# An attention and whitening kernel on one core: the rest of Phi formed on GpSimd and moved by a transfer, and one block of transposes put ahead of one block of products

### What is the reference?

```python
theta = einsum('bhwc,cd->bhwd', x, w_theta).reshape(B, N, 32)
phi   = maxpool2x2(einsum('bhwc,cd->bhwd', x, w_phi)).reshape(B, M, 32)
attn  = softmax(einsum('bnd,bmd->bnm', theta, phi), axis=-1)
g     = maxpool2x2(einsum('bhwc,cd->bhwd', x, w_g)).reshape(B, M, 128)
y     = sigma * (einsum('bnm,bmd->bnd', attn, g) @ w_out) + x
# then over all 65536 positions of all images, C = 256:
f     = (y as C x 65536) - mean
cov   = (1 - 1e-3) * (f @ f.T) / (n - 1) + 1e-3 * I
out   = gamma * (inverse(cholesky(cov)) @ f) + beta
```

### Which lines change?

`phi_lo` is taken out of VectorE's program and put into GpSimd's, at the same step, ahead of `split_x` of that step; it writes a tile `phi_rest` of its own (rows 0 to 31), and SyncE moves it two steps later to rows 64 to 95 of `phi`. The first chunk of an image waits for these transfers. `dump`, the unused output of the sum of exponentials, has one buffer where it had two. In the second stage the transposes of tile 1 come ahead of the product of tile 0, behind a wait for `bias`.

```diff
+        phi_rest = sb("phi_rest", [DA, 2, P], F32R)
...
-        dump = sb("dump", [P, 2, M], mybir.dt.bfloat16)
+        dump = sb("dump", [P, M], mybir.dt.bfloat16)
...
                     def exp_sum(k):
                         t, j = divmod(CHUNK0 + k, NC)
                         act.wait_ge(s_max, k + 1)
-                        if k >= 2:
-                            act.wait_ge(s_z, k - 1)
-                        act.activation(dump[:, k % 2, :], half_of("chunk", k), ACT.Exp,
+                        if k >= 1:
+                            act.wait_ge(s_z, k)
+                        act.activation(dump[:, :], half_of("chunk", k), ACT.Exp,
...
+                    def phi_rest_rows(k):
+                        buf, place = which(k)
+                        cols = slice(place * P, (place + 1) * P)
+                        sp.wait_ge(s_philo, k + 1)
+                        sp.dma_start(phi[2 * DA:3 * DA, buf, cols].bitcast(F32),
+                                     phi_rest[:, k % 2, :].bitcast(F32)).then_inc(s_prest[k % 2], 16)
...
                         if k is not None:
                             third_theta(k)
                             second_phi(k)
+                        k = projected(q, STACK_STEPS, 3)
+                        if k is not None:
+                            phi_rest_rows(k)
...
                             pe.wait_ge(s_copied[image % 2], 32 * TILES * ((image + 1) // 2))
-                            pe.wait_ge(s_philo, done)
+                            pe.wait_ge(s_prest[0], 8 * done)
+                            pe.wait_ge(s_prest[1], 8 * done)
...
-                    def phi_lo(k):
-                        buf, place = which(k)
-                        dve.wait_ge(s_phihi, k + 1)
-                        cols = slice(place * P, (place + 1) * P)
-                        dve.tensor_tensor(phi[2 * DA:3 * DA, buf, cols], phi_pool[:, k % 2, :],
-                                          phi[0:DA, buf, cols].bitcast(F32), ALU.subtract).then_inc(s_philo, 1)
...
-                        k = projected(q, STACK_STEPS, 1)
-                        if k is not None:
-                            phi_lo(k)
...
+                    def phi_lo(k):
+                        buf, place = which(k)
+                        pool.wait_ge(s_phihi, k + 1)
+                        if k >= 2:
+                            pool.wait_ge(s_prest[k % 2], 16 * (k // 2))
+                        cols = slice(place * P, (place + 1) * P)
+                        pool.tensor_tensor(phi_rest[:, k % 2, :], phi_pool[:, k % 2, :],
+                                           phi[0:DA, buf, cols].bitcast(F32), ALU.subtract).then_inc(s_philo, 1)
...
                             split_y(t - 2)
+                        k = projected(q, STACK_STEPS, 1)
+                        if k is not None:
+                            phi_lo(k)
                         k = projected(q, XHI_STEPS, 1)
...
             for k in range(SLOTS):
                 if first and first_ready and k < 2:
                     if k == 1:
+                        pe.wait_ge(s_free, 1)
+                        turn(n, 1)
                         product(n, 0, first)
-                        turn(n, 1)
                     continue
```

More of the change, by code:

```diff
@@ L151, in attention_whitening_kernel @@
         s_sum = sem("s_sum")
+        s_prest = [sem("s_prest0"), sem("s_prest1")]
         s_copied = [sem("s_copied0"), sem("s_copied1")]
@@ L343, in exp_sum @@
                     act.wait_ge(o_max, k + 1)
-                    if k >= 2:
-                        act.wait_ge(o_z, k - 1)
-                    act.activation(dump[:, k % 2, :], areas[k], ACT.Exp,
+                    if k >= 1:
+                        act.wait_ge(o_z, k)
+                    act.activation(dump[:, :], areas[k], ACT.Exp,
                                    bias=neg_max[:, t % TURNS, j:j + 1].bitcast(F32),
@@ L638, in _ @@
                         sp.wait_ge(s_copied[k], 32 * TILES * len(range(2 - k, GROUP, 2)))
+                        sp.wait_ge(s_prest[k], 8 * TILES * (GROUP - 1))
                     white.sync(sp)
@@ L1483, in attention_whitening_kernel @@
         OUTS = len(out_sb)
-        white_sems = (w_turn, w_hi, w_lo, sem("w_mm"), sem("w_outa"), sem("w_outv"), [sem(f"w_st{k}") for k in range(OUTS)])
+        white_sems = (w_turn, w_hi, w_lo, sem("w_mm"), sem("w_outa"), sem("w_outv"), [sem(f"w_st{k}") for k in range(OUTS)], f_bias)
         white = whitening(nc, 0, landed, white_sems, yN, outT, y_slots, out_sb, stored(), ps_scores, ps_st, ps_oy, ident,
@@ L1673, in whitening @@
     first_ready = turn == 0
-    s_turn, s_hi, s_lo, s_mm, s_outa, s_outv, s_st = sems
+    s_turn, s_hi, s_lo, s_mm, s_outa, s_outv, s_st, s_free = sems
     turned = [ps_scores[:, k, :].rearrange("p (a n) -> p a n", a=2) for k in range(2)]
```

### Where does the old version spend its time?

The page is one execution under the profiler, slowest core; times in us unless marked ns, Lnnn a source line. Parts: engine busy times, 40 slices in busy tenths (PEclk is TensorE's granted clock), DMA queues, the critical chain, the costliest instruction groups (busy, mean ns, idle before and its releaser), DMA issues.

```text
span 2544.4 us, 36029 instructions
## 1 busy us (share of the span) xinstructions
PE 2476.2 (97%) x10828; PEld 1807.8 (71%) x10828; DVE 1884.8 (74%) x2458; ACT 1780.8 (70%) x3077; POOL 1464.3 (58%) x1160
## 2 busy tenths in 40 slices
PE   8999999999999999999999999999999999999998
PEld 4676767676767676776767676767676677888886
DVE  6877787878777787878787878787878655666665
ACT  5777777777777777777777777777777761555554
POOL 3566666666767676666676767666666662111111
PEclk9999999999999999999999999999999999999999
DMA  4445545455555464645464645555545445999994
GB/s 139 123 121 146 129 131 137 123 141 135 137 131 145 120 153 113 155 115 148 122 154 119 157 119 144 127 130 132 144 118 133 112 114 198 347 356 354 357 356 186
DMA packets 198232, 414.71 MB, mean 163 GB/s; under 512 B 91696, under 2 KB 95920, under 8 KB 198064
## 3 DMA queue, kind: packets, MB, share of 16 engines
q1 hardware_dynamic: 160800, 278.94, 36.2%
q0 software_dynamic: 36720, 133.71, 21.2%
q10 hardware_dynamic: 544, 0.07, 0.0%
HBM read 201.72 MB, written 134.22 MB: 132 GB/s over the span
## 4 chain that ended last, share of the span: by engine, by line
PE 90%; DVE 4%; issue 3%; DMA 1%; ACT 1%; SPq 0%; DVEq 0%; ACTq 0%; POOL 0%; POOLq 0%
PE ps_oy L776 20%; PE ps_scores L704 9%; PE ps_st L743 9%; PE ps_scores L495 5%; PE ps_scores L1711 4%; PE ps_scores L496 4%; PE ps_oy L766 3%; PE ps_oy L767 3%; PE ps_oy L772 3%; PE ps_oy L791 2%; PE ps_oy L792 2%; PE ps_oy L793 2%; PE ps_scores L683 2%; PE ps_scores L682 2%; PE ps_scores L673 2%
## 5 line engine op out<-in xcount | busy, mean ns | idle before, releaser
L879 ACT ACTIVATE dump<-ps_scores,neg_max 128x1024 bf16<-128x1024 f32 x503 | 560.3, 1114 | 293.9 <-DVE neg_max L1010 291.9
L887 ACT ACTIVATE e_val<-ps_st 128x512 f32<-128x512 f32 x1024 | 592.6, 596 | 224.0 <-PE ps_st L743 219.8
L1161 POOL TENSOR_TENSOR e_lo<-e_val,e_hi 128x512 fp32r<-128x512 f32 x384 | 521.4, 1358 | 354.1 <-ACT e_hi L896 333.6
L1010 DVE TENSOR_REDUCE neg_max<-ps_scores 128x1 fp32r<-128x1024 f32 x503 | 613.1, 1221 | 114.6 <-PE ps_scores L704 111.2
L776 PE MATMUL ps_oy<-e_val,g_val 128*128 128x512 f32 x1280 | 660.4, 597 | 0.0
L743 PE MATMUL ps_st<-theta,phi 97*128 97x512 f32 x1024 | 487.9, 477 | 4.3 <-ACT e_val L887 2.2
L704 PE MATMUL ps_scores<-phi,theta 96*128 96x512 f32 x1006 | 411.6, 491 | 38.4 <-ACT dump L879 36.6
L1173 POOL TENSOR_TENSOR y_split<-y_val,y_split 128x1024 fp32r<-128x1024 f32 x127 | 323.2, 2545 | 196.5 <-DVE y_split L1068 196.5
L704 PEld LDWEIGHTS ps_scores<-phi,theta 96*128 96x128 f32 x1006 | 188.3, 192 | 200.0 <-issue 129.4
L1143 POOL TENSOR_TENSOR x_lo<-x_raw,x_hi 128x1024 fp32r<-128x1024 f32 x118 | 288.3, 2444 | 14.3 <-ACT x_hi L848 14.3
L1060 DVE SCALAR_TENSOR_TENSOR y_val<-ps_oy,recip,x_nat 128x256 f32<-128x256 f32 x512 | 223.5, 478 | 76.5 <-PE ps_oy L793 74.0
(11 more groups left out here) (232 smaller groups left out, 4714.2 us busy)
## 6 DMA issues: line engine op xcount, KB each, us to landing
x_nat<-in_xN SPq DMA_DIRECT2D x128, 512.0 KB, 5.4
y_spill<-y_val SPq DMA_DIRECT2D x127, 512.0 KB, 3.0
y_sum<-y_val POOLq DMA_DIRECT2D x127, 512.0 KB, 6.0
x_raw<-in_xT SPq DMA_DIRECT2D x120, 512.0 KB, 3.9
theta<-y_spill SPq DMA_DIRECT2D x64, 512.0 KB, 6.3
y_split<-y_spill SPq DMA_DIRECT2D x64, 512.0 KB, 6.4
out<-y_val POOLq DMA_DIRECT2D x64, 512.0 KB, 6.0
out<-x_nat POOLq DMA_DIRECT2D x64, 512.0 KB, 6.0
```

The costliest lines, as they stand in the source:

```text
L879: act.activation(dump[:, k % 2, :], half_of("chunk", k), ACT.Exp, bias=neg_max[:, t % TURNS, j:j + 1].bitcast(F32), accum_out=total[:, t % ...
L887: act.activation(e_val[:, q % RING, :], ps_st[:, q % 2, :], ACT.Exp).then_inc(s_e, 1)
L1010: dve.tensor_reduce(neg_max[:, t % TURNS, j:j + 1], half_of("chunk", k), AX.X, ALU.max, negate=True).then_inc(s_max, 1)
L1161: pool.tensor_tensor(e_lo[:, splits(q) % SPLIT_RING, :], e_val[:, q % RING, :], e_hi[:, splits(q) % SPLIT_RING, :].bitcast(F32), ALU.subtr ...
```

### How fast was the old version?

| | us |
|---|---|
| device time, median of 3 runs (lowest, highest) | 2542.37 (2540.82, 2543.91) |
| the profiled execution: its own time | 2546.3 |
| the profiled execution: span of the trace | 2544.4 |
| PE busy (share of the span) | 2476.2 (97%) |
| DVE busy | 1884.8 (74%) |
| ACT busy | 1780.8 (70%) |
| POOL busy | 1464.3 (58%) |
| `phi_lo` on DVE (L993), 120 times: one, min / median / max | 0.282 / 0.922 / 2.389 |
| transfer phi<-phi (16 KB) issued at 1844.43, step 44 of an image: to landing | 1.8 |
| first chunk of the next image in that image (step 46): start on PE | 1848.45 |

### What was expected?

TensorE, busy 97% of the span, was taken to bound both stages. 2542.4 - 35 (waits per image) - 3 (second stage) = 2504 us; likeliest 2506, range 2498 to 2525 us.

### Faster or slower?

The kernel needs nearly the same time, 0.37% less.

The changed kernel took 2532.67 us (median of 9 runs, 2529.18 to 2538.12) against 2542.37 us (9 runs, 2539.07 to 2547.04): a ratio of 0.9963, 95% interval 0.9951 to 0.9975. The forecast was 2506 us with 2498 to 2525. The gain is 9.7 us where 36 were forecast. The profiled execution took 2529.4 us (span 2527.5), 17 us less than that of before. It is one of the fastest runs, and its first load also landed 2.2 us earlier (first product at 9.34 us against 11.52), so the pair of traces shows more than the medians.

A forecast was written before the change was run, and what follows sets the result against it.

The forecast's parts named there:

- The small subtraction of Phi's rest on VectorE causes the wait of 2.4 us; without it the maximum comes 2.37 us earlier: First stage, once per image: the subtraction beside GpSimd's split of x takes 2.37 us, delaying residual, row maximum and TensorE's chunk.
- The residual isn't stretched in turn: First stage: condition for the maximum's 2.37 us, that the residual, which reads PSUM, isn't lengthened once the subtraction is gone.
- What is added is some 0.4 us on GpSimd, 120 times, and a transfer: Cost of the moved subtraction: some 0.4 us each on GpSimd, estimated from its 1.36 us for 512 columns, plus a transfer.
- its later splits and the transfers as the risks: Slower side: transfers landing 3 to 4 us after issue and GpSimd's later splits holding up attend: 2550 us; slower 0.05.
- the gain of 35 us: First stage: all but about 0.1 us of each wait before a chunk goes, fifteen times 2.35 us.
- The last transfer of an image lands 0.9 us ahead of the chunk: End of each image: with a transfer of 1.8 us the rest lands near 1847.5, the chunk starts at 1848.45; no new wait.
- The second stage gains 3 us: Start of second stage: tile 1 is turned during VectorE's last split; second product starts near 2157.1 instead of 2160.38.

### Why was the prediction wrong?

**The main cause.** The change took away one wait of TensorE per image (15 times, 36.6 us in all) and made another of the same size (15 times, 38.1 us). VectorE's subtraction for the rest of theta at step 31 of an image took 0.68 us before and 5.77 us after, since GpSimd's new subtraction for Phi now runs ahead of its split of y. The rest of theta starts inside it and lasts until GpSimd's split of y and split of x are done. The sum of moments behind it comes 2.7 us later, the half of `ps_scores` that the next projection needs comes free as much later, and TensorE waits 2.5 us. With GpSimd's new subtraction put behind its split of y in that one place of the changed kernel, and nothing else touched, the rest of theta took 0.68 us, both waits were absent, and the kernel took 2480.85 us against 2545.58 us for the kernel before.

**"The small subtraction of Phi's rest on VectorE causes the wait of 2.4 us; without it the maximum comes 2.37 us earlier": right.** In the changed kernel that wait is gone, and the maximum starts 2.6 us after its step's chunk where it started 5.33 us after it, 2.73 us earlier (0.32 us of it because the rest of theta ahead of it took less). With the subtraction left out of the kernel before and nothing put in its place, the time fell by 52 us (2490.97 against 2543.31 us) and no other wait of that size came up.

**"The residual isn't stretched in turn": right.** Its two instructions took 0.88 us beside GpSimd's split of x.

**"What is added is some 0.4 us on GpSimd, 120 times, and a transfer": the step that failed.** The length was about right (0.45 us in the median, 0.65 us in the mean). But it was counted as GpSimd's time alone, with its later splits and the transfers as the risks, and the gain of 35 us was kept whole. What it does to VectorE was left out, although the forecast had itself explained 2.37 us of VectorE by an operation of GpSimd beside it. Moving work from one to the other shifts where each one's operations start against the other's. A start of theta's rest 0.06 us ahead of GpSimd's split cost 0.68 us, a start 0.61 us inside GpSimd's subtraction 5.77 us. Every place where VectorE computes the rest of theta, one SBUF tile minus another, had to be looked up beside GpSimd's new order: eight per image, and one of them gave back about 2.5 us of TensorE's time, 15 times.

The Trainium skill, "SBUF — State Buffer", section "SBUF: two separate sides", says that VectorE with two SBUF inputs and a GpSimd operation that reads SBUF take a shared pair of ports as an exclusive lock: the first to start holds it for its instruction, the other is fully blocked. By that, both long durations are VectorE blocked; no run here looks at the ports themselves. The traces agree: the subtractions from two SBUF tiles were the long ones (2.37, 5.77 us), while the residual, with one operand in PSUM, never took more than 0.486 us in 512 instructions before. The traces add that an operation that waits can miss its turn: the 5.77 us go past the ends of GpSimd's new subtraction and of its split of y, and through its split of x.

**"The last transfer of an image lands 0.9 us ahead of the chunk": right.** After the change the last one, issued at 1829.00 us, landed after 1.7 us (1.8 us were forecast), 1.5 us ahead of its chunk at 1832.18 us. All 120 took 3.5 us in the median to land, but TensorE never waited for one. With the transfers kept and only GpSimd's subtraction left out the kernel took 2489.31 us, so the transfers and SyncE's queue cost nothing that shows.

**"The second stage gains 3 us": mis-sized, 1.1 us in the trace after.** From the bias to the second product it was 8.69 us before and 7.56 us after. The forecast had put the eight transposes that go ahead into VectorE's shadow, at no cost to the first product. What that is worth hung on TensorE's clock. In the trace after the granted clock stood at 0.50 (1.2 GHz) from 0.5 us ahead of the bias on: the transposes took 1.93 us, and the first product started 3.15 us after the bias instead of 1.34 us. In the changed kernel without GpSimd's subtraction it stood at 1.00 (2.4 GHz) throughout: the transposes took 1.06 us, the first product started 1.57 us after the bias, and the second 4.52 us after it. With the old order the clock fell too, 2.1 us after the bias in the trace before (8.69 us), and ahead of the bias with VectorE's subtraction left out (9.10 us). With the clock low from ahead of the bias in both orders, the new one saved 1.5 to 1.8 us (9.10 us against 7.56 us, and against 7.29 us in the kernel before with the new order alone). No trace has the old order at full clock, so the gain there is open.

**What is left of the gain.** A quiet image lasts 129.84 us before (from 1206.83 to 1336.67, the copy of g in two images) and 129.41 us after (1323.23 to 1452.64): about 0.4 us, 15 times, is 6 to 7 us. 0.3 us of it is a small wait ahead of the moments that went away (4.6 us in all). With 1.1 us in the second stage that is about 8 of the 9.7 us measured; the rest is within the scatter of the medians. The two traces lie 17 us apart: 2.2 us are the earlier first load, and the clock fell to 1.2 GHz behind 7 of the 15 waits before and 4 of 15 after, for 31 and 17 us in all. At half the clock that is some 7 us, an estimate from these stretches.

**A term that the forecast had not.** Taking the wait away for good is worth more than its length. Before, images at a granted clock of 1.00 lasted 129.9 us and some with a mean of 0.97 to 0.99 up to 133.1 us, with the clock at its lower level (0.50, 1.2 GHz) from the end of the wait on. With GpSimd's subtraction put behind its split of y the clock stayed at 1.00 through the stream and no image lasted over 127 us. Of 64.7 us gained by that kernel some 50 are 15 times 129.84 - 126.48 us, and about 13 are the surplus of the slower images in the trace before. Of the 3.36 us per quiet image 2.7 are the wait and a small one ahead of the moments; TensorE was also busy some 0.4 us less, and why is not shown. The changed kernel still had slower images (132.1 us at 0.97), as it still had the wait.

What stays open: why VectorE's subtraction isn't served between two operations of GpSimd in one place and is in another, and what decides in which images the clock falls after the same 2.4 us of waiting.

### What carries over to other kernels?

When work moves between VectorE and GpSimd, its own length is the small part: write down which operations of the two now start side by side, and look for every VectorE operation with two SBUF operands that would start inside a run of GpSimd operations. One such operation ahead of something that frees a buffer for TensorE can give back the whole gain; here moving a 0.45 us operation behind a neighbour was worth 52 us. And after a change that moved little, compare the lists of waits: a line that vanished and a line of the same size that appeared say at once that the gain was exchanged.

### What did the runs show of the hardware?

- A subtraction of 32 x 512 from two SBUF tiles on VectorE took 0.68 us where it started 0.06 us ahead of GpSimd's split, and 5.77 us when it started 0.61 us after a GpSimd subtraction that was followed by two more (1.16, 2.65 and 2.61 us). It ended 0.56 us after the last of them. A subtraction of 32 x 128 that started 0.65 us after GpSimd's split of y ended 0.15 us after that split (2.39 us in all), though GpSimd's next operation followed at once.
- GpSimd's subtraction of 32 x 128 took 0.45 us where VectorE's operation beside it read PSUM, and 1.16 us where it started beside VectorE's cast of `y_split` (0.68 us, SBUF to SBUF).
- One pause of TensorE of 2.4 us per image, in a stream where it is otherwise hardly idle (127.02 us busy of 129.90), was followed in 7 of 15 images (4 of 15 with the change) by a granted clock of 0.50, 1.2 GHz. Such images took up to 3 us more (133.1 against 129.9 us); in the streams of the three kernels without the pause the clock was 1.00 from 60 us on.
